# Queries of ten phases sent to their sequence's rows by DMA, and part of the mixture's pass-through added by VectorE in PSUM

### What is the reference?

```python
# x, ctx: 32 sequences x 64 tokens x 128 features; 16 heads of 8
h  = layernorm(x)
h  = LN1(h + mha(h, h, mask_self))        # phase "S"
h  = LN2(h + mha(h, ctx, mask_cross))     # phase "C"
h  = LN3(h + relu(h @ W1 + b1) @ W2 + b2)
x  = x + h
z  = layernorm(x)                         # the mixture works on z
s  = sigmoid(z @ Wr); top 2 of 8 by s + bias; cw = normalised weights
routed = sum over e<4 of cw[e] * ((silu(z @ Wg[e]) * (z @ Wu[e])) @ Wd[e])
routed += cw[4] * z + cw[6] * z + cw[7] * relu(z)
out = x + routed + causal_conv4(z) + conv_b
```

### What does the change do?

For S of groups 2 to 7 and C of groups 2 to 5 (ten phases of sixteen) the queries are projected once, with dense permuted weights, as one product of 256 columns. ScalarE adds the bias while it copies them out of PSUM, and four DMAs move them to the rows of their sequence. The other six phases keep the padded projection. The order of rows in a key tile changes to fit. In the mixture, the term with `cw[4] + cw[6]` leaves ScalarE and GpSimd: VectorE adds it, one operation for each pair, into the PSUM bank before it adds the rest. GpSimd's sum of x and b3 is now made in place. The lists of calls on all engines, the order in which the three PSUM banks are used, and the order of some loads are changed too.

```diff
+        BY_DMA = {"S": range(2, GROUPS), "C": range(2, GROUPS - 2)}
+        qT = {ph: sb(f"qT_{ph}", [P, 2, TOK]) for ph in "SC"}
...
+            def spread_queries(ph, g):
+                sp.wait_ge(qT_ready[ph], g + 1)
+                sp.wait_ge(scores_done, NUMBER[ph, g - 2, 1] + 1)
+                src = qT[ph][:, g % 2].rearrange("r (p b q) -> r p b q", p=PAIRS, q=SEQ)
+                for rr in range(2):
+                    for b in range(2):
+                        sp.dma_start(qz[ph][g % 2][b:P:2, rr, :, b, :],
+                                     src[HALF * rr:HALF * rr + HALF, :, b, :]).then_inc(queries_in[ph][g % 2], 16)
...
+            def project_plain_q(ph, g):
+                pe.wait_ge(wp_plain_ready, 1 + "SC".index(ph))
+                bank_free("d" + ph, g)
+                pe.wait_ge(xe_ready, g + 1) if ph == "S" else pe.wait_ge(zT_ready["S"], g + 1)
+                mm(spare("d" + ph, g)[:, 0:TOK], wp["q" + ph][:], xeT(g)[:, 0] if ph == "S" else x1T(g),
+                   start=True, stop=True).then_inc(q_done[ph], 1)
...
+            def queries_fm(ph, g):
+                psum = spare("d" + ph, g)
+                act.wait_ge(q_done[ph], g + 1)
+                if g - 2 in BY_DMA[ph]:
+                    queries_landed(act, ph, g - 2)
+                i = "SC".index(ph)
+                nc.scalar.activation(qT[ph][:, g % 2], psum[:, 0:TOK], ACT.Identity, bias=qT_bias[:, i:i + 1]
+                                     ).then_inc(qT_ready[ph], step(ph, g))
...
-                    pe.wait_ge(q_ready[ph], g + 1)
+                    queries_landed(pe, ph, g) if g in BY_DMA[ph] else pe.wait_ge(q_ready[ph], g + 1)
...
             def add_passes(g):
                 pool.wait_ge(pass_ready, g + 1)
                 again(pool, "rest", g, out_ready)
-                nc.gpsimd.tensor_tensor(rest(g), pass_x(g), pass_r(g), ALU.add).then_inc(rest_step, 1)
-                pool.wait_ge(rest_step, g + 1)
-                nc.gpsimd.tensor_tensor(rest(g), rest(g), xnew(g), ALU.add).then_inc(rest_ready, 1)
+                pool.wait_ge(xnew_ready, g + 1)
+                nc.gpsimd.tensor_tensor(rest(g), pass_r(g), xnew(g), ALU.add).then_inc(rest_ready, 1)
...
             def finish(g):
                 psum = spare("acc", g)
                 dve.wait_ge(acc_done, g + 1)
+                dve.wait_ge(cw_ready, g + 1)
+                for p in range(PAIRS):
+                    part = psum[:, p * P:(p + 1) * P]
+                    last = nc.vector.scalar_tensor_tensor(out=part, in0=z["4"](g)[:, p], scalar=c46(g)[:, p:p + 1], in1=part,
+                                                          op0=ALU.mult, op1=ALU.add)
+                last.then_inc(pass_step, 1)
+                dve.wait_ge(pass_step, g + 1)
                 dve.wait_ge(rest_ready, g + 1)
...
             def passes(g):
                 act.wait_ge(cw_ready, g + 1)
-                again(act, "pass", g, rest_step)
+                again(act, "pass", g, rest_ready)
                 for p in range(PAIRS):
-                    nc.scalar.activation(pass_x(g)[:, p], z["4"](g)[:, p], ACT.Copy, scale=c46(g)[:, p:p + 1])
                     last = nc.scalar.activation(pass_r(g)[:, p], z["4"](g)[:, p], ACT.Relu, scale=cw(g)[:, p, EXP + 3:EXP + 4])
```

More of the change, by code:

```diff
@@ L68, in program @@
                 w[ph][n] = sb(f"w{n}_{ph}", [P, P])
-        wp = {n: sb(f"wp_{n}", [P, P]) for n in ("id", "kS", "kC")}
+        wp = {n: sb(f"wp_{n}", [P, P]) for n in ("id", "kS", "kC", "qS", "qC")}
         wz = sb("wz", [P, 2, 2, 2 * P])
@@ L183, in both @@
             return {ph: sem(f"{name}_{ph}") for ph in "SC"}
-        q_done, q_ready, kT_ready = both("q_ps"), both("q_r"), both("kT_r")
+        q_done, q_ready, qT_ready = both("q_ps"), both("q_r"), both("qT_r")
+        queries_in = {ph: [sem(f"queries_{ph}{i}") for i in range(2)] for ph in "SC"}
+        kT_ready = both("kT_r")
         keys_in = [[sem(f"keys{i}_{rr}") for rr in range(2)] for i in range(NB)]
@@ L210, in program @@
         tapped_ready, conv_step, conv_ready = sem("tapped"), sem("conv_step"), sem("conv_r")
-        pass_ready, rest_step, rest_ready, out_ready = (sem(n) for n in ("pass_r", "rest_step", "rest_r", "out_r"))
+        pass_ready, pass_step, rest_ready, out_ready = (sem(n) for n in ("pass_r", "pass_step", "rest_r", "out_r"))
         def again(engine, of, g, *ends):
@@ L270, in before, with step, queries_landed @@
             return ENDS[last], last_g + 1
+        def step(ph, g):
+            same = [i for i in range(g) if (i in BY_DMA[ph]) == (g in BY_DMA[ph])]
+            return g - same[-1] if same else g + 1
+        def queries_landed(engine, ph, g):
+            engine.wait_ge(queries_in[ph][g % 2], 64 * len([i for i in BY_DMA[ph] if i <= g and i % 2 == g % 2]))
         def keys_landed(engine, g, rr):
@@ L285, in spread @@
                 for b in range(2):
-                    queue.dma_start(ka[HR * b + h:P:2 * HR, slots(g), rr, h, :],
+                    queue.dma_start(ka[2 * h + b:P:2 * HR, slots(g), rr, h, :],
                                     kT[HALF * rr + h:HALF * rr + HALF:HR, g % 2, :, b, :]).then_inc(keys_in[g % NB][rr], 16)
@@ L350, in _ @@
             load_tokens(6)
-            load_tokens(7)
             spread_keys(3, 0)
             spread_keys(3, 1)
-            load_mix()
+            spread_queries("S", 3)
             load_ffn()
+            spread_keys(4, 0)
             spread_keys(4, 1)
-            spread_keys(4, 0)
+            spread_queries("S", 4)
+            load_tokens(7)
+            spread_queries("C", 2)
             spread_keys(5, 0)
+            spread_queries("S", 5)
             spread_keys(5, 1)
             spread_keys(6, 1)
+            spread_queries("C", 3)
             spread_keys(6, 0)
+            spread_queries("S", 6)
+            spread_queries("S", 7)
+            spread_queries("C", 4)
             spread_keys(7, 0)
             spread_keys(7, 1)
+            load_mix()
+            spread_queries("C", 5)
             store(0)
@@ L471, in layer_output @@
                 pool.wait_ge(xb3_ready, g + 1)
-                nc.gpsimd.tensor_tensor(xnew(g), xnew(g), xb3(g), ALU.add).then_inc(xnew_ready, 1)
+                nc.gpsimd.tensor_tensor(xnew(g), xnew(g), x_all[:, g], ALU.add).then_inc(xnew_ready, 1)
             def add_taps(g):
@@ L504, in residual_biases @@
                 pool.wait_ge(pool_res, 1)
-            scales("pre", 0)
             clear_cross_mask()
-            scales("pre", 1)
             clear_values(0)
             self_mask()
+            scales("pre", 0)
+            scales("pre", 1)
+            zero_keys(1)
+            residual_self(0)
             residual_biases()
-            residual_self(0)
-            zero_keys(1)
             scales("pre", 2)
+            scales("pre", 3)
+            scales("pre", 4)
+            residual_self(1)
@@ L515, in _ @@
+            plus_bias(0)
             clear_values(1)
             zero_keys(2)
-            scales("pre", 3)
+            plus_bias(1)
             clear_values(2)
-            residual_self(1)
             zero_keys(3)
-            residual_self(2)
-            scales("pre", 4)
+            clear_values(3)
             roots("S", 0)
             shifts("S", 0)
-            clear_values(3)
+            scales("pre", 5)
+            residual_self(2)
+            scales("pre", 6)
+            roots("S", 1)
@@ L539, in _ @@
+            residual_self(4)
+            residual_self(5)
             shifts("C", 0)
             roots("S", 3)
-            residual("C", "S", row("g1"), res1_b[:], 2)
-            scales("pre", 7)
+            clear_taps()
+            plus_bias(2)
+            plus_bias(3)
             shifts("S", 3)
             roots("C", 1)
+            scales("pre", 7)
+            roots("S", 4)
+            residual("C", "S", row("g1"), res1_b[:], 2)
+            residual_self(6)
             shifts("C", 1)
-            roots("S", 4)
+            shifts("S", 4)
@@ L547, in _ @@
+            roots("C", 2)
+            plus_bias(4)
             residual("3", "C", row("g2"), res2_b[:], 0)
-            shifts("S", 4)
-            residual_self(5)
+            residual("C", "S", row("g1"), res1_b[:], 3)
+            shifts("C", 2)
+            roots("S", 5)
             roots("3", 0)
-            roots("C", 2)
+            residual("3", "C", row("g2"), res2_b[:], 1)
+            residual("3", "C", row("g2"), res2_b[:], 2)
+            roots("3", 1)
             shifts("3", 0)
-            layer_output(0)
@@ L569, in _ @@
-            residual("C", "S", row("g1"), res1_b[:], 5)
[L570 to L577, removed]
+            plus_bias(5)
+            residual_self(7)
+            shifts("3", 1)
+            residual("C", "S", row("g1"), res1_b[:], 4)
+            layer_output(0)
@@ new lines, in _ @@
+            shifts("C", 3)
+            roots("S", 6)
+            layer_output(1)
+            shifts("S", 6)
+            scales("4", 0)
```

(390 more changed lines are left out.)

398 lines of the change are left out of this document (155 added, 243 removed), and 35 rows, old and new, of the table SPARE.

### What did one profiled run look like?

One profiled execution on the slowest core, in us unless ns is written; L12 is line 12 of the kernel. 1 busy time (PEld: TensorE's weight loads), 2 busy tenths in 40 slices (PEclk: granted clock), 3 DMA queues, 4 the chain that ended last, 5 costly groups with the idle time before them and its releaser, 6 DMA issues.

```text
span 246.7 us, 7179 instructions
## 1 busy us (share of the span) xinstructions
PE 222.3 (90%) x2602; PEld 191.4 (78%) x2602; DVE 173.0 (70%) x489; ACT 182.8 (74%) x365; POOL 147.8 (60%) x293
## 2 busy tenths in 40 slices
PE   1889999899999999999998999899999998958754
PEld 1677877787887988988896988788978986747554
DVE  1326496987796966868678797979976567685661
ACT  5627756957949849868696789689889877776991
POOL 7788008233054061051485199659998998988885
PEclk9999999999999999999999999999999999997999
DMA  5811111415100000000000000000000000000002
GB/s 162 243 35 32 47 32 32 137 27 154 27 21 3 24 22 24 26 4 0 3 0 22 25 0 4 1 3 4 0 3 21 4 0 23 25 0 1 21 24 64
DMA packets 16950, 8.01 MB, mean 32 GB/s; under 512 B 4500, under 2 KB 16660, under 8 KB 16916
## 3 DMA queue, kind: packets, MB, share of 16 engines
q1 hardware_dynamic: 15796, 7.06, 10.2%
q10 hardware_dynamic: 1120, 0.50, 0.7%
HBM read 4.40 MB, written 1.05 MB: 22 GB/s over the span
## 4 chain that ended last, share of the span: by engine, by line
PE 38%; POOL 27%; DVE 12%; issue 11%; ACT 7%; ACTq 2%; DMA 1%; POOLq 1%; DVEq 0%
PE bankS L1432 6%; PE bankM L1495 5%; PE bankO L1452 4%; PE bankS L1423 4%; DVE rowmax L653 3%; PE bankM L1464 3%; PE bankM L1580 3%; PE bankM L1547 3%; PE bankM L1529 2%; POOL conv L479 2%; POOL res L430 2%; POOL root L449 2%; POOL res L432 2%; DVE prob L657 2%; POOL xb L464 1%
## 5 line engine op out<-in xcount | busy, mean ns | idle before, releaser
L653 DVE TENSOR_REDUCE rowmax<-bankS 128x16 f32<-128x1024 f32 x32 | 38.9, 1215 | 9.0 <-PE bankS L1423 8.9
L1022 ACT ACTIVATE prob<-prob 128x1024 f32<-128x1024 f32 x32 | 33.5, 1055 | 14.9 <-DVE prob L657 14.7
L657 DVE TENSOR_TENSOR prob<-bankS,rowmax 128x1024 f32<-128x1024 f32 x32 | 39.2, 1224 | 1.1
L1029 ACT ACTIVATE probT<-bankS 128x1024 f32<-128x1024 f32 x32 | 31.8, 1019 | 4.6 <-PE bankS L1432 4.6
L1452 PEld LDWEIGHTS bankO<-vbd,probT 128*64 128x64 f32 x1024 | 31.3, 138 | 3.8 <-issue 3.7
L1432 PE MATMUL bankS<-const,prob 128*128 128x128 f32 x256 | 33.0, 274 | 0.6 <-ACT prob L1022 0.5
L1452 PE MATMUL bankO<-vbd,probT 128*64 128x18 f32 x1024 | 32.8, 211 | 0.1
L1432 PEld LDWEIGHTS bankS<-const,prob 128*128 128x128 f32 x256 | 28.6, 141 | 2.5 <-ACT prob L1022 2.0
L1580 PE MATMUL bankM<-wgu_sb,z4T 128*128 128x256 f32 x64 | 17.8, 409 | 3.3 <-DVE c L746 2.0
L425 POOL TENSOR_TENSOR res_S<-xn,rows 128x256 f32<-128x256 f32 x8 | 5.8, 726 | 21.2 <-DVE y_S L687 20.9
L449 POOL TENSOR_TENSOR root_C<-mv_C,const 128x2 f32<-128x2 f32 x8 | 5.6, 704 | 21.2 <-DVE mv_C L674 21.2
(11 more groups left out here) (157 smaller groups left out, 555.0 us busy)
## 6 DMA issues: line engine op xcount, KB each, us to landing
ka<-kT SPq DMA_DIRECT2D x120, 16.0 KB, 1.8
x_all<-x SPq DMA_DIRECT2D x8, 128.0 KB, 3.0
ctx_sb<-ctx SPq DMA_DIRECT2D x8, 128.0 KB, 3.4
out<-y_out SPq DMA_DIRECT2D x8, 128.0 KB, 1.8
rows<-rows_d SPq DMA_DIRECT2D x1, 640.0 KB, 4.5
w_sb<-w SPq DMA_DIRECT2D x2, 256.0 KB, 4.1
const<-const_d ACTq DMA_DIRECT2D x1, 136.0 KB, 2.7
ka<-kT ACTq DMA_DIRECT2D x8, 16.0 KB, 2.0
```

Of the source, the lines that this page charges most:

```text
L653: nc.vector.tensor_reduce(out=rowmax[:, b, :], in_=sc, op=ALU.max, axis=AX_X).then_inc(max_done, 1)
L657: nc.vector.tensor_tensor(prob[:, b, :].rearrange("p (h k) -> p h k", k=SEQ), sc, rowmax[:, b, :].rearrange("p (h k) -> p h k", k=1).broad ...
L1022: nc.scalar.activation(prob[:, n % 2, :], prob[:, n % 2, :], ACT.Exp).then_inc(exp_done, 1)
L1029: nc.scalar.activation(probT[:, n % 2, :], PAIR[n % 2][:].rearrange("p a c -> p (a c)"), ACT.Copy).then_inc(copied, 1)
```

### What were the times without the change?

| what | value |
|---|---|
| median of 3 runs | 250.93 us (248.94 to 251.6) |
| the profiled execution | 248.48 us, span 246.7 us |
| PE busy | 222.3 us, 90% of the span, 2602 matmul instructions |
| ACT busy | 182.8 us, 74% |
| DVE busy | 173.0 us, 70% |
| POOL busy | 147.8 us, 60% |
| chain that ended last, by engine | PE 38%, POOL 27%, DVE 12%, issue 11%, ACT 7% |

### What was expected?

The prediction took TensorE to set the pace where queries are projected, and GpSimd as busiest in the last 45 us. It summed 6.5 - 1 + 2 - 0.5 = 7 us less, near 244 us, 8 times in 10 between 238 and 250.5.

### Did it help?

Slower: a run takes 1.2% more time than it did.

| | before | after |
|---|---|---|
| median | 249.44 us (248.48 to 254.24, 20 runs) | 253.5 us (250.48 to 258.76, 20 runs) |
| ratio | | 1.0117, 95% interval 1.0088 to 1.0147 |
| profiled execution, span | 248.48 us, 246.7 us | 255.47 us, 253.7 us |
| PE busy, and the rest of the span | 222.3 us, 24.4 us | 221.0 us, 32.7 us |

The change made the kernel 1.2% slower. The ratio leaves out the executions that took over 1.5% more than the fastest of their kernel, the medians do not; the profiled execution after is one of these longer ones.

The account below looks back on a forecast made before the run.

Parts of the forecast that it names:

- What is taken from TensorE comes off the end nearly whole, 6.5 us.: Query projections: TensorE sets the pace, so ten phases with plain projection save 0.65 us each, 6.5 us.
- I charge 1 us in all for scores that wait.: Scores after the queries' new DMA trip, on the keys' queue: waiting was to cost 1 us in all.
- The queries are projected well ahead of their scores.: Query DMAs: early projection was the reason to charge only 1 us, though a spread of keys held the chain 3.25 us.
- the sum: Whole kernel: 6.5 - 1 + 2 - 0.5 = 7 us less, near 244 us.
- GpSimd gives 2 us in the tail, VectorE takes back 0.5.: Last 45 us: GpSimd loses one 0.73 us addition per group, 2 us counted; VectorE's last PSUM pair costs 0.5 us.
- The way to the other side: Queue holds queries behind keys awaiting old scores: ten 1 us TensorE stalls, perhaps tail stalls, 254 us; slower 0.12.

### Why was the prediction wrong?

The main cause of the measured 1.2% loss is the 40 small DMAs of queries that one queue has to start beside its DMAs of keys. SyncE's queue starts one every 0.64 us or so, and the 40 took it 27.6 us. With these 40 left out (so that ten phases are scored with old queries) the ratio went from 1.0117 to 0.9836: 7.0 us. With 10 of the 40 kept, one per phase, it was 0.9823, so the wait for a landing costs nothing that shows. That it is the starting of the DMAs, and not the bytes that they move, is argued from the traces (DMA engines busy for at most a quarter, keys landing no later) and not shown by a run of its own. A second cause, not part of the described idea, is GpSimd's new list: five fills and a mask stand ahead of the scales of group 0, and TensorE's first transposes begin at 10.39 us and not at 7.47. With these calls put back, the ratio was 0.9945; this alone also turns the loss into a small gain. With the calls put back and the 40 DMAs left out it was 0.9785.

- *"What is taken from TensorE comes off the end nearly whole, 6.5 us."* The mechanism was right and the size nearly so. With both losses out of the way TensorE was busy for 216.7 us against 222.3, and idle as long as before (24.6 against 24.4 us), so 5.6 us of work came off a span that went from 246.7 to 241.3 us. In the profiled execution of the change as made, TensorE was busy for 221.0 us, at a granted clock of 0.971 against 0.988 with both losses out, and idle for 32.7 us.
- *"I charge 1 us in all for scores that wait."* This is the step that failed: it measured 7.0 us. The forecast took the length of one trip on the chain (3.25 us) and called it hidden, since queries are projected early. It didn't count the issues. The queue's timeline before the change had the answer: between 15 and 59 us it rested for 0.4 us in all, so a DMA added there moves every one behind it. Between 15 and 105 us it rested for 13.5 us, and half of the new DMAs, 20, were started there, 13 us at 0.65 us each. Its longest rest, 25.6 us, lay behind that stretch. The scores' waits on DMA went from 0.8 to 7.7 us, for queries (3.6) and also for keys (4.1), which now stand behind queries in the queue.
- *"The queries are projected well ahead of their scores."* For self-attention that was so: the queue waited 0.9 us for such queries. It was of no use, since the DMA is started when the queue comes to it: between 15.34 and 61.08 us the chain that ended last ran through the queue almost without a break. Cross-attention queries were late for the queue (18.3 us in three waits), but the scores did not wait for their landing.
- *The start was not in the sum.* The forecast spoke of reordered lists only for the tail. At the start they delayed TensorE's first transposes by 2.9 us, and the queue's first DMA of keys, which waits for the keys of group 0, from 12.44 to 15.34 us; that the full queue passed this delay on is likely but not shown. With the calls put back alone the kernel gained 4.3 us.
- *"GpSimd gives 2 us in the tail, VectorE takes back 0.5."* Undone alone, this part made the kernel take 261.99 us, ratio 1.0423 against 1.0117, so in these lists it is worth 7.6 us; the undone form ran in lists made for the other one, so this isn't the price of the idea by itself, and shows the sign at most. With both losses out the kernel gained 5.4 us, no more than TensorE's 5.6 us of saved work, so a gain of the tail does not show there. VectorE's pair of additions measured 0.70 us, where 0.5 was estimated.
- *The way to the other side* was named with its time, 254 us, and given 0.12; 253.5 us was measured. That the number fits is in part luck. The condition was a queue that holds queries back behind keys that wait for old scores. Before the change the queue waited 6.1 us for scores; in the kernel after it has no such wait. It held queries and keys back because it had others to start, and a part of the loss came from the start, which that way did not have. The right queue was named, for another reason, and the rows for the right one could have been read beforehand.

The Trainium skill, "DMA: Bandwidth & Descriptors", section "Issuing engines are not separate DMA queues", says that starting DMAs on several engines only saves the sequencer's time for starting them, which is usually small relative to the DMA itself. The trace does not agree on "small": 0.64 us to start against 1.9 us from issue to landing, with the DMA engines busy for at most a quarter of the stretches between 20 and 140 us, while the queue was starting DMAs for 115.6 of the 125 us from 15 to 140 us (all but its gaps of over 0.3 us). No run here started queries from another engine, so whether that would help wasn't tried.

What stays open: what the query part is worth in lists made for it. With the query part undone in the lists of the change the kernel took 267.73 us, but VectorE alone waited 21.9 us there for projections at their new places, so this measures the order more than the part. Open too is what the rest of the new order of calls costs or gives.

### What carries over to other kernels?

Price a DMA by two numbers, the time its queue needs to start it and the time until it lands, and before adding small ones add up the issue time that the queue already has in that stretch: work hidden by early issue is only hidden if the queue is free. Going from four per phase to one recovered as much here as leaving all out, but that kernel moved only a quarter of the queries, so one DMA that does the work of four is still to be priced. When a change comes with new lists, compare the first microseconds of every engine too: here fills put ahead of the first dependent operation moved TensorE's first transposes by 2.9 us and cost 4.3 us.

### What did the runs show of the hardware?

A wait on a DMA also cost clock. TensorE waited up to 2.6 us for queries that landed at 64 us, and the stretch from 60 to 80 us had a granted clock of 0.91, part of it at 1.2 GHz and the rest at 2.4 GHz. Eight products of scores on the chain took twice as long in the slow part as 8 us later (start, length):

```profile
66.11 1.71 PE bankS L1478 x8
74.28 0.86 PE bankS L1478 x8
```

All three profiled kernels that carry the 40 DMAs have 0.91 in this stretch: the change itself, with GpSimd's first calls put back, and with the mixture part undone. The kernels with the 40 DMAs left out, with 10 of them kept, and with the DMAs left out and GpSimd's calls put back have 1.00, and TensorE is busy there for all 20.00 us. So idle TensorE time of this kind is paid for more than once. The stretch from 230 us on had 0.76 in the kernel after; no run shows why.

SyncE's queue started a DMA of keys 0.64 us after the one before, and one of queries 0.65 us after (medians); they landed 1.8 and 1.9 us after their own start.
